# Token weights of the dense experts: spread over the rows by DRAM transfers in place of TensorE products

## The edit

The transfer queue stores the rows of `wT` that belong to experts in a DRAM tensor `spread_rows` when the stage begins. For each chunk and each pick it then loads one 128 x 512 tile with the row of weights repeated over the rows: one transfer of 128 rows in layers 2 and 3, two transfers of 64 rows in layer 1. The tiles form a ring of four. A refill waits until the last product that reads the tile is done, and each tile has a semaphore of its own for landing. The spread products, the copies, the cuts, the `pick` table and the three copies of the weight rows are gone.

```diff
-def experts_stage(nc, name, src, wT, experts, blocks, shared, w, function, finish, up=True, bias=False):
+def experts_stage(nc, name, src, wT, experts, blocks, shared, w, function, finish, up=True, bias=False, spread=None):
...
-        RING = 3
+        RING, WRING = 3, 4
...
-        pick = st.sb("pick", [96, picks, P], BF16) if picks else None
-        w_rows = st.sb("w_rows", [96, TOK]) if picks else None
-        w_parts = st.sb("w_parts", [96, TOK], BF16) if picks else None
-        w_rest = st.sb("w_rest", [96, CH]) if picks else None
-        w_mid = st.sb("w_mid", [96, CH], BF16) if picks else None
...
-        weight = [st.sb(f"weight{i}", [P, CH]) for i in range(2)]
+        weight = [st.sb(f"weight{i}", [P, CH]) for i in range(WRING)]
...
-        wb_ps = st.ps("wb_ps", [P, CH])
...
+        OF = 1 if not picks or blocks[0] == blocks[1] else 2
+        spread_in = [st.sem(f"spread_in{i}") for i in range(WRING)]
+        IN_CHUNK = 16 * OF * picks // WRING
         loads = [(gate_w[:, :, :], w["gate_w"]), (down_w[:, :, :], w["down_w"])]
-        if picks:
-            loads.append((pick[:, :, :], w["pick"]))
-            loads += [(w_rows[32 * j:32 * j + 32, :], wT[0:32, :]) for j in range(3)]
...
+            if picks:
+                sp.dma_start(spread[:, :], wT[0:experts, :]).then_inc(sem("stored"), 16)
             for dst, s in loads:
                 sp.dma_start(dst, s).then_inc(sem("w_loaded"), 16)
+            if picks:
+                sp.wait_ge(sem("stored"), 16)
+                for c in range(NCH):
+                    for k in range(picks):
+                        n = picks * c + k
+                        if n >= WRING:
+                            before = n - WRING
+                            sp.wait_ge(sem("weighed"), NB * (before // picks) + last_of[before % picks] + 1)
+                        for j in range(OF):
+                            rows = slice(j * P // OF, (j + 1) * P // OF)
+                            sp.dma_start(weight[k % WRING][rows, :],
+                                         spread[OF * k + j:OF * k + j + 1, c * CH:(c + 1) * CH].to_broadcast([P // OF, CH])
+                                         ).then_inc(spread_in[k % WRING], 16)
+                for i in range(WRING):
+                    sp.wait_ge(spread_in[i], IN_CHUNK * NCH)
...
-                    if i < NW and first_of[blocks[i]] == i:
-                        if i == 0:
-                            pe.wait_ge(sem("w_cut"), after(c, 2, 2))
-                        reuse(pe, sem("weight_copied"), c, blocks[i], 1, picks)
-                        pe.matmul(wb_ps[:, :], pick[:, blocks[i], :], w_parts[:, bass.ds(c * CH, CH)],
-                                  start=True, stop=True).then_inc(sem("spread"), 1)
...
-                    if i < NW and first_of[blocks[i]] == i:
-                        k = blocks[i]
-                        act.wait_ge(sem("spread"), after(c, picks, k + 1))
-
-                        if k >= 2:
-                            act.wait_ge(sem("weighed"), after(c, NB, last_of[k - 2] + 1))
-                        elif not isinstance(c, int):
-                            act.wait_ge(sem("weighed"), after(c, NB, 0))
-                        act.activation(weight[k % 2][:, :], wb_ps[:, :], ACT.Copy).then_inc(sem("weight_copied"), 1)
...
-                    pool.wait_ge(sem("weight_copied"), after(c, picks, blocks[i] + 1))
+                    pool.wait_ge(spread_in[blocks[i] % WRING], after(c, IN_CHUNK, 16 * OF * (blocks[i] // WRING + 1)))
                     reuse(pool, sem("down_done"), c, i, RING)
                     if i > 0 or not isinstance(c, int):
                         pool.wait_ge(sem("weighed"), after(c, NB, i))
-                    pool.tensor_tensor(hid[i % RING][:, :], mid[i % RING][:, :], weight[blocks[i] % 2][:, :],
+                    pool.tensor_tensor(hid[i % RING][:, :], mid[i % RING][:, :], weight[blocks[i] % WRING][:, :],
...
-            def cut(c):
-
-                columns = bass.ds(c * CH, CH)
-                if not isinstance(c, int) or c > 0:
-                    dve.wait_ge(sem("w_cut"), after(c, 2, 0))
-                dve.tensor_scalar(w_parts[:, columns], w_rows[:, columns], 1.0, None, ALU.mult).then_inc(sem("hi_cut"), 1)
-                dve.wait_ge(sem("hi_cut"), after(c, 1, 1))
-                dve.tensor_tensor(w_rest[:, :], w_rows[:, columns], w_parts[:, columns], ALU.subtract).then_inc(sem("rest_made"), 1)
-                dve.wait_ge(sem("rest_made"), after(c, 1, 1))
-                dve.tensor_scalar(w_mid[:, :], w_rest[:, :], 1.0, None, ALU.mult).then_inc(sem("mid_cut"), 1)
-                dve.wait_ge(sem("mid_cut"), after(c, 1, 1))
-                dve.tensor_scalar(w_parts[32:64, columns], w_mid[32:64, :], 1.0, None, ALU.mult).then_inc(sem("w_cut"), 1)
-                dve.tensor_tensor(w_parts[64:96, columns], w_rest[64:96, :], w_mid[64:96, :], ALU.subtract).then_inc(sem("w_cut"), 1)
...
-                    if picks and i == 2 and not (isinstance(c, int) and c == NCH - 1):
-                        cut(c + 1)
...
-                        dve.wait_ge(sem("weight_copied"), after(c, picks, blocks[i] + 1))
+                        dve.wait_ge(spread_in[blocks[i] % WRING], after(c, IN_CHUNK, 16 * OF * (blocks[i] // WRING + 1)))
...
-                dve.wait_ge(sem("w_loaded"), 16 * len(loads))
-                cut(0)
...
+        spread_rows = nc.dram_tensor("spread_rows", (32, TOK), F32, kind="Internal").ap()
```

More of the change, by code:

```diff
@@ L2385, in experts_stage @@
         hid = [st.sb(f"hid{i}", [P, CH]) for i in range(RING)]
-        weight = [st.sb(f"weight{i}", [P, CH]) for i in range(2)]
+        weight = [st.sb(f"weight{i}", [P, CH]) for i in range(WRING)]
         g_ps = [st.ps(f"g_ps{i}", [P, CH]) for i in range(2)]
         u_ps = [st.ps(f"u_ps{i}", [P, CH]) for i in range(2)] if up else None
-        wb_ps = st.ps("wb_ps", [P, CH])
         out_ps = st.ps("out_ps", [P, CH])
-        names = ("w_loaded gate_done up_done spread weight_copied acted multiplied weighed down_done updated "
-                 "hi_cut rest_made mid_cut w_cut").split()
+        names = "w_loaded gate_done up_done stored acted multiplied weighed down_done updated".split()
         S = {n: st.sem(n) for n in names}
         sem = lambda n: S[n]
+        OF = 1 if not picks or blocks[0] == blocks[1] else 2
+        spread_in = [st.sem(f"spread_in{i}") for i in range(WRING)]
+        IN_CHUNK = 16 * OF * picks // WRING
         loads = [(gate_w[:, :, :], w["gate_w"]), (down_w[:, :, :], w["down_w"])]
-        if picks:
-            loads.append((pick[:, :, :], w["pick"]))
-            loads += [(w_rows[32 * j:32 * j + 32, :], wT[0:32, :]) for j in range(3)]
         if up:
@@ L2539, in step @@
                         dve.wait_ge(sem("acted"), after(c, NB, i + 1))
-                        dve.wait_ge(sem("weight_copied"), after(c, picks, blocks[i] + 1))
+                        dve.wait_ge(spread_in[blocks[i] % WRING], after(c, IN_CHUNK, 16 * OF * (blocks[i] // WRING + 1)))
                         reuse(dve, sem("down_done"), c, i, RING)
                         dve.wait_ge(sem("weighed"), after(c, NB, i))
-                        dve.tensor_tensor(hid[i % RING][:, :], act_sb[i % RING][:, :], weight[blocks[i] % 2][:, :],
+                        dve.tensor_tensor(hid[i % RING][:, :], act_sb[i % RING][:, :], weight[blocks[i] % WRING][:, :],
                                           ALU.mult).then_inc(sem("weighed"), 1)
@@ L2619, in program @@
             experts_stage(nc, "e1", hT, wT, 32, list(range(16)) + [None], 1, weights("m1_"),
-                          ACT.Silu, gated(1, 5, xT))
+                          ACT.Silu, gated(1, 5, xT), spread=spread_rows[0:32])
         norm_stage(nc, "n2a", xT, hT, consts["ones_over_d"], factor(2, 1), factor(2, 0))
@@ L2628, in program @@
             experts_stage(nc, "e2", hT, wT, 8, [i // 2 for i in range(16)], 0, weights("m2_"),
-                          ACT.Gelu, gated(2, 5, xT), up=False, bias=True)
+                          ACT.Gelu, gated(2, 5, xT), up=False, bias=True, spread=spread_rows[0:8])
         norm_stage(nc, "n3a", xT, hT, consts["ones_over_d"], factor(3, 1), factor(3, 0))
@@ L2655, in program @@
             experts_stage(nc, "e3", nT, wT, 8, [i // 2 for i in range(16)], 0, weights("m3_"),
-                          ACT.Relu, plus, up=False)
+                          ACT.Relu, plus, up=False, spread=spread_rows[0:8])
             add_stage(nc, "add3", xT, hT, factor(3, 5))
@@ L2736, in shape_constants @@
         out[n + "before"] = ((owner[:, None] == owner[None, :]) & (f[:, None] < f[None, :])).astype(np.float32)
[L2737 to L2742, removed]
     d = f % 64 // HD
```

## What the kernel has to compute

```python
h = jax.nn.relu(jnp.einsum('ecd,edf->ecf', xe, w1))
ye = jnp.einsum('ecf,efd->ecd', h, w2) * gates[..., None]
y = jnp.zeros_like(xf).at[tok.reshape(-1)].add(ye.reshape(-1, d))
```

## The kernel as it stood

| | before |
|---|---|
| median of 3 runs | 4504.83 us (4496.37 to 4507.5) |
| the profiled execution: its time, its span | 4506.87 us, 4505.0 us |
| PE busy | 3536.3 us (78%) |
| DVE busy | 2223.9 us (49%) |
| ACT busy | 1782.7 us (40%) |
| POOL busy | 841.0 us (19%) |
| spread product, L2440, PE, x256 | 98.8 us busy |
| copy to `weight`, L2479, ACT, x256 | 152.7 us busy, 597 ns each |
| mean granted TensorE clock | 0.878 |

### One profiled run, no edit

The page is one execution under the profiler, slowest core; times in us unless marked ns, Lnnn a source line. Parts: engine busy times, 40 slices in busy tenths (PEclk is TensorE's granted clock), DMA queues, the critical chain, the costliest instruction groups (busy, mean ns, idle before and its releaser), DMA issues. The chain is left out here.

```text
span 4505.0 us, 86571 instructions
## 1 busy us (share of the span) xinstructions
PE 3536.3 (78%) x32848; PEld 1943.5 (43%) x32848; DVE 2223.9 (49%) x4752; ACT 1782.7 (40%) x3433; POOL 841.0 (19%) x836
## 2 busy tenths in 40 slices
PE   4999278749994999589999869862988855997498
PEld 2554255425552444245555434331555523554243
DVE  3665552234444333255556433352999944654333
ACT  2444112113332444334334435564777713443143
POOL 1110017411100444222122013200000002120032
PEclk7999589968996999789999979975899967998699
DMA  2221043212211000122222010025000022220100
GB/s 76 57 60 28 11 162 45 30 41 68 53 41 48 1 0 0 26 45 45 45 41 43 8 36 0 0 81 84 1 1 1 1 76 59 62 55 12 41 0 19
DMA packets 203477, 169.28 MB, mean 38 GB/s; under 512 B 93570, under 2 KB 178180, under 8 KB 198564
## 3 DMA queue, kind: packets, MB, share of 16 engines
q1 hardware_dynamic: 191860, 155.29, 14.1%
q0 software_dynamic: 11264, 8.92, 1.5%
HBM read 106.94 MB, written 52.46 MB: 35 GB/s over the span
## 5 line engine op out<-in xcount | busy, mean ns | idle before, releaser
L601 ACT ACTIVATE att_prob<-att_slot 128x768 f32<-128x768 f32 (+1 forms) x384 | 283.7, 739 | 462.8 <-PE att_slot L494 315.1
L707 DVE TENSOR_REDUCE att_neg<-att_slot 128x6 f32<-128x768 f32 (+1 forms) x384 | 330.0, 862 | 239.8 <-PE att_slot L469 146.9
L2455 PE MATMUL e_out_ps<-e_hid,e_down_w 128*128 128x512 f32 x784 | 396.4, 595 | 1.9 <-POOL e_hid L2498 1.9
L1179 DVE TENSOR_REDUCE att_neg<-att_slot 128x6 f32<-128x768 f32 x256 | 244.9, 957 | 228.1 <-PE att_slot L975 224.5
L1100 ACT ACTIVATE att_prob<-att_slot 128x768 f32<-128x768 f32 x256 | 207.4, 810 | 330.7 <-PE att_slot L989 330.7
L2479 ACT ACTIVATE e_weight<-e_wb_ps 128x512 f32<-128x512 f32 x256 | 152.7, 597 | 372.7 <-PE e_wb_ps L2440 352.4
L2443 PE MATMUL e_g_ps<-main_hT,e_gate_w 128*128 (+1 forms) x528 | 271.3, 597 | 0.0
L2498 POOL TENSOR_TENSOR e_hid<-e_act,e_weight 128x512 f32<-128x512 f32 x128 | 164.0, 1281 | 474.9 <-PE e_out_ps L2455 194.6
L2543 DVE TENSOR_TENSOR e_hid<-e_act,e_weight 128x512 f32<-128x512 f32 x128 | 88.6, 692 | 318.8 <-PE e_out_ps L2455 202.1
L2455 PEld LDWEIGHTS e_out_ps<-e_hid,e_down_w 128*128 128x128 f32 x784 | 146.1, 189 | 197.3 <-issue 159.2
L2498 POOL TENSOR_TENSOR e_hid<-e_mid,e_weight 128x512 f32<-128x512 f32 x128 | 162.3, 1268 | 282.1 <-PE e_out_ps L2455 136.6
(11 more groups left out here) (443 smaller groups left out, 7378.2 us busy)
## 6 DMA issues: line engine op xcount, KB each, us to landing
stack_rows<-att_parts SPq DMA_DIRECT2D x192, 96.0 KB, 2.3
att_qst<-stack_rows SPq DMA_DIRECT2D x96, 96.0 KB
att_kst<-stack_rows SPq DMA_DIRECT2D x96, 96.0 KB
att_qst<-stack_rows SPq DMA_DIRECT2D x96, 64.0 KB
att_kst<-stack_rows SPq DMA_DIRECT2D x96, 64.0 KB
e_gate_w<-in_m_gate_w SPq DMA_DIRECT2D x6, 1024.0 KB, 5.1
e_down_w<-in_m_down_w SPq DMA_DIRECT2D x6, 1024.0 KB, 9.8
diff_q<-att_parts SPq DMA_DIRECT2D x64, 96.0 KB, 2.1
```

The source lines that it names most:

```text
L601: act.activation(prob[(k // 2) % 2][:, 2 * (k % 2):2 * (k % 2) + 2, :], x[:, :, 0:SW], ACT.Exp, scale=SCALE).then_inc(sem("exped"), 1)
L707: dve.tensor_reduce(neg[:, 2 * k:2 * k + 2, :], x, AX.X, ALU.max, negate=True).then_inc(sem("maxed"), 1)
L1179: dve.tensor_reduce(neg[:, :, k, :], x, AX.X, ALU.max, negate=True).then_inc(sem("maxed"), 1)
L2455: pe.matmul(out_ps[:, :], down_w[:, i, :], hid[i % RING][:, :], start=(i == 0 and not bias), stop=(i == NB - 1)).then_inc(sem("down_done"), 1)
```

## Measured

New time over old: 0.9823, so faster.

The changed kernel takes 4421.83 us (median of 4 runs, 4417.74 to 4433.53) where the kernel before took 4504.82 (4 runs). The ratio is 0.9823, 95% interval 0.98 to 0.9846: 83 us less.

A forecast was written before the change was run, and what follows sets the result against it. The prediction took TensorE's queue to bound the dense experts stages of layers 1 to 3. Products, cuts and loads summed as 4504.8 - 56 - 8 - 15 = 4426 us, range 4410 to 4450.

The forecast's parts named there:

- TensorE sets the pace in the dense stages: Dense experts stages, layers 1 to 3: TensorE's queue sets the time; removing 256 spread products of 0.22 us saves 56 us.
- What ScalarE loses is worth nothing: Dense stages: ScalarE is busy only 19.59 of 47 us in a layer 1 chunk, so relieving it gains nothing.
- The three cuts between the last load and the first product go: Start of each dense stage: cutting the weights takes 2.8 us before the first product, three times, 8 us saved.
- The lighter loads bring 5 us a stage: Stage starts: some 1.5 MB less to load, 5 us a stage, 15 us in all, the least certain term.
- The transfers of the tiles fit in: Layer 1: one tile per 2.58 us, 100 GB/s; two 2.3 us transfers fit a refill of about 10.3 less 1.3 us.
- The way to the other side: Layer 1: half transfers do not overlap, 4.6 us a tile, 589 us for 376, kernel near 4670 us; slower given 0.05.

## Afterwards

### Why the prediction was right in its main term and what it mis-sized

The forecast was 4426 us, the kernel takes 4421.8. The main cause of the gain is that 256 bf16 products left TensorE's queue, in stages where TensorE had next to no idle time (busy for 380.27 of 380.30 us in layer 1). They account for 53 to 55 of 83 us. The rest is that the three stages start 27.9 us sooner, since their loads are lighter and nothing is computed between the last load and the first product.

- *TensorE sets the pace in the dense stages, and each spread product holds it 0.22 us, 56 us in all.* Right. The bodies of the three stages (first product to the start of the last down product) are 54.7 us shorter, and with only the products put back, on constant data and with no one waiting for them, the bodies grew by 53.4 us and the kernel took 4481.15 us. The granted clock of the layer 1 body was 0.99 before and after, so it has no part in this. The Trainium skill's page "FP8 and Floating Point Precision", section "TensorE Precision Notes", says that a true FP32 product takes four passes through the array; the traces agree, 0.86 us for an f32 product of 512 columns against 0.22 us for the bf16 one.
- *What ScalarE loses is worth nothing.* Right. With the 256 copies put back alone the three bodies took 814.9 us, against 815.0, and ScalarE still waited 204.6 us for TensorE in layer 1.
- *The three cuts between the last load and the first product go, 8 us.* Right: in layer 1 the first product started 2.8 us after the last load had landed, and after the change 0.05 us.
- *The lighter loads bring 5 us a stage, 15 in all, counted as bytes: some 1.5 MB less a stage at 213 GB/s.* The mechanism was right and the size was off. The starts of the stages (first transfer issued to first product) went from 63.9 to 36.0 us, 27.9 less, of which 8.3 are the cuts and 19.6 the loads. The count of bytes alone would give 7 us a stage, 21 in all, and the prediction kept 15 of them without giving a reason. That 21 lies near 19.6 is luck in part, as the net figure hides two prices that bytes do not give. The store, 0.8 MB in three stages or 4 us at that rate, cost 8 to 9 us where it was issued ahead of the loads: with it issued behind them, and so with the first tiles later too, the starts took 27.1 us in place of 36.0, and with the first tiles alone held back 35.0. The loads that left, 5.5 MB or 26 us at that rate, were worth 63.9 - 8.3 - 27.1 = 28.5 us where nothing is added before the first product, and 38 us where they were put back beside the store and the first tiles (starts of 73.9 us in place of 36.0). The two do not simply add up.
- *The transfers of the tiles fit in.* Right, with more room than was argued, though each took longer than the 2.3 us taken for it. They landed in 2.9 us (128 KB) and 3.0 us (256 KB) in the median, 96 GB/s in layer 1, and even with two tiles in the ring in place of four the bodies stayed at 815.0 us. The Trainium skill's page "DMA: Bandwidth & Descriptors", section "Anatomy of one DMA", gives for transfers issued from GpSimd a fixed 2.0 us plus the bytes at 436 GB/s, which would be an estimated 2.3 us for 128 KB and 2.6 for 256 KB. The transfers here, from the sync queue, took 0.6 and 0.4 us longer.
- *The way to the other side, 4.6 us a tile because the two halves follow each other.* It did not come about. The halves were issued 0.44 to 0.6 us apart and overlapped in flight; TensorE was busy for all of a stretch of 43.5 us in layer 1, where a chunk takes 43.8.

The terms of the forecast made 79 us of the 83 that were gained: that of the loads was 4.6 us short (15 against 19.6), that of the products 1.3 too large (56 against 54.7), and that of the cuts was met (8 against 8.3).

### What to carry to other kernels

Where TensorE has no gap, a small product that only spreads a row costs its place in the queue, and a transfer from DRAM can take its place as long as the tiles land within the time that the ring and the lag of the consumer give. An engine's idle time that a DMA ended is a loss only if TensorE waits in turn, so compare the sums of idle time and not the names of the releasers. In a stage that starts when its loads have landed, price small extra transfers by when the last load lands, not by their bytes alone, and issue nothing ahead of the loads that is needed later than they are: the store of 0.1 to 0.5 MB cost 8 to 9 us in three stages by its place alone.

### What the runs showed of the hardware that was not expected

- A store of 32 rows of 16 KB out of SBUF, issued ahead of the loads, made the first load behind it land 6.7 us after its issue in place of 4.9, and with 8 rows, in layer 3, 8.0 in place of 5.6. Until the 32 rows had landed the DMA engines moved 177 GB/s, afterwards 422.
- The issue of the second load behind that store took 1.87 us in place of 0.42, in layers 2 and 3 as well, where it has 8 rows (1.73 and 1.75 us). With the store behind the loads it is 0.42 us in all three stages. The first load, ahead of it, is already late.
- SBUF copies of 32 rows of 16 KB moved 210 GB/s at a DMA share of 0.99, where loads of 128 rows from DRAM moved 427 at 1.02. With a table of 0.2 to 0.4 MB, three such copies a stage (1.8 to 2.0 MB) were worth 28.5 us of the first products in three stages where nothing was added ahead of these, and 38 us where the store and the first tiles ran beside them.
- 256 KB spread from a single row of DRAM over 128 rows landed in 3.0 us; as two halves issued 0.44 to 0.6 us apart, each half landed in 2.9 us.
